# Two gated units: W2's product formed transposed, chunk ends moved into later chunks, weights loaded in pieces

**Profile.** The page is one execution under the profiler, slowest core; times in us unless marked ns, Lnnn a source line. Parts: engine busy times, 40 slices in busy tenths (PEclk is TensorE's granted clock), DMA queues, the critical chain, the costliest instruction groups (busy, mean ns, idle before and its releaser), DMA issues. The chain is left out here.

```text
span 5154.3 us, 82911 instructions
## 1 busy us (share of the span) xinstructions
PE 4152.3 (81%) x25572; PEld 2767.8 (54%) x25572; DVE 3103.4 (60%) x5268; ACT 2483.8 (48%) x4334; POOL 1586.5 (31%) x2192
## 2 busy tenths in 40 slices
PE   4799999753999994749999997586996977699687
PEld 2444444343999992324444442465665756466465
DVE  1788878441444543748778674595663459656344
ACT  1377777612545541217767665234553433355333
POOL 1232323124000005011111111377881037688200
PEclk9699999976999997859989788798998989899788
DMA  7321321122121113361422221334541023444111
GB/s 227 40 33 31 52 36 33 51 100 104 49 85 52 65 36 119 122 116 25 65 43 45 43 43 42 129 122 152 157 152 50 29 80 120 136 152 154 50 37 37
DMA packets 323308, 413.94 MB, mean 80 GB/s; under 512 B 40804, under 2 KB 232162, under 8 KB 319133
## 3 DMA queue, kind: packets, MB, share of 16 engines
q1 hardware_dynamic: 274812, 257.43, 15.7%
q0 software_dynamic: 43552, 148.12, 13.5%
q10 hardware_dynamic: 4608, 4.20, 0.2%
HBM read 252.57 MB, written 156.19 MB: 79 GB/s over the span
## 5 line engine op out<-in xcount | busy, mean ns | idle before, releaser
L600 DVE TENSOR_REDUCE G_mpart<-G_pm 128x1 f32<-128x512 f32 (+3 forms) x1024 | 618.7, 652 | 223.4 <-PE G_pm L489 216.3
L600 DVE TENSOR_REDUCE B_mpart<-B_pm 128x1 f32<-128x512 f32 (+3 forms) x1024 | 618.4, 652 | 153.7 <-PE B_pm L489 145.9
L579 ACT ACTIVATE G_p<-G_psc 128x1024 f32<-128x1024 f32 (+1 forms) x576 | 532.7, 976 | 155.7 <-PE G_psc L526 154.2
L579 ACT ACTIVATE B_p<-B_psc 128x1024 f32<-128x1024 f32 (+1 forms) x576 | 532.3, 977 | 131.1 <-PE B_psc L526 129.3
L489 PE MATMUL G_pm<-G_ks,G_qs 48*128 48x512 f32 (+3 forms) x1664 | 468.9, 426 | 109.3 <-DMA G_ks<-G_one 58.8
L489 PE MATMUL B_pm<-B_ks,B_qs 48*128 48x512 f32 (+3 forms) x1664 | 451.9, 408 | 74.6 <-DMA B_ks<-B_one 41.8
L489 PEld LDWEIGHTS G_pm<-G_ks,G_qs 48*128 48x128 f32 x1664 | 255.7, 215 | 431.8 <-DVE G_mpart L600 210.6
L1849 POOL TENSOR_SCALAR J_pr<-J_pr,J_rc 128x256 f32<-128x256 f32 x512 | 462.5, 915 | 40.7 <-DVE J_rc L1987 38.3
L489 PEld LDWEIGHTS B_pm<-B_ks,B_qs 48*128 48x128 f32 x1664 | 240.7, 200 | 383.7 <-DVE B_mpart L600 216.8
L504 PE MATMUL G_po<-G_p,G_v 128*32 128x512 f32 (+3 forms) x2560 | 328.9, 596 | 0.1
L526 PE MATMUL G_psc<-G_qs,G_ks 50*128 50x512 f32 (+3 forms) x1280 | 309.0, 420 | 9.6 <-issue 7.1
(11 more groups left out here) (302 smaller groups left out, 8167.1 us busy)
## 6 DMA issues: line engine op xcount, KB each, us to landing
J_v<-lve SPq DMA_DIRECT2D x64, 520.0 KB, 3.8
J_k<-lkT SPq DMA_DIRECT2D x64, 512.0 KB, 4.9
lve<-I_v SPq DMA_DIRECT2D x64, 260.0 KB, 2.1
lqT<-I_tT SPq DMA_DIRECT2D x64, 256.0 KB, 2.4
lkT<-I_tT SPq DMA_DIRECT2D x64, 256.0 KB, 2.8
J_q<-lqT SPq DMA_DIRECT2D x64, 256.0 KB, 3.9
ein<-Z_z SPq DMA_DIRECT2D x8, 1228.0 KB
E_xin<-ein POOLq DMA_DIRECT2D x8, 1152.0 KB, 6.2
```

What stands on the lines that cost most here:

```text
L579: act.activation(p[:, t % PSLOTS, 2 * pr:2 * pr + 2, span(t)], psc[:, 2 * pr:2 * pr + 2, span(t)], ACT.Exp, scale=SC).then_inc(e_done[pr], 1)
L600: dve.tensor_reduce(mpart[:, heads[0] % 2, a:z, qb, kc], pm[slots[e]][:, 0:len(heads) * w].rearrange("p (h k) -> p h k", k=w), AX, ALU.max ...
```

**Timings so far.**

| | us |
|---|---|
| time, median of 3 runs | 5179.93 (5146.67 to 5185.18) |
| profiled execution, its own time | 5155.78 |
| span in its trace | 5154.3 |
| TensorE busy | 4152.3 (81%) |
| VectorE busy | 3103.4 (60%) |
| ScalarE busy | 2483.8 (48%) |

**Computes.**

```python
def _layer(x, wqkv, qs, ksc, wo, lg, lb, w1, b1, w2, b2):
    ...
    x = x + o @ wo
    h = shift_token(x)
    mu = h.mean(-1, keepdims=True)
    var = h.var(-1, keepdims=True)
    h = (h - mu) / jnp.sqrt(var + 1e-05) * lg + lb
    h = h @ w1 + b1
    a, g = jnp.split(h, 2, axis=-1)
    h = a * jax.nn.gelu(g, approximate=False)
    x = x + h @ w2 + b2
    return x
```

**Modification.** Pieces that are only renamed, removed without a successor, or set-up of semaphores are cut.

```diff
...
-        bb = sb("bb", [P, D], F32)
+        bb = sb("bb", [P, KC], F32)
...
-        y = sb("y", [P, SUB, D], F32)
+        yT = sb("yT", [P, KC, CH], F32)
...
-        pO = [ctx.enter_context(nc.psum_tensor(f"{tag}pO{i}", [P, CH], F32)) for i in range(2)]
...
+        pO = ctx.enter_context(nc.psum_tensor(f"{tag}pO", [P, KC, CH], F32))
...
-        def skewed(eng, first, body):
-            first(0)
-            with eng.Fori(0, NCK // 2 - 1) as m:
+        def skewed(eng, body):
+            body(0, 0, 0, 0, 2)
+            body(1, 0, 1, 1, 2)
+            with eng.Fori(1, NCK // 2 - 1) as m:
                 for u in range(2):
-                    body(m * 2 + u, m, u, True)
-            body(NCK - 2, NCK // 2 - 1, 0, True)
-            body(NCK - 1, NCK // 2 - 1, 1, False)
-        def chunks(eng, body):
-            with eng.Fori(0, B) as b:
-                with eng.Fori(0, CPB // 2) as pair:
-                    for u in range(2):
-                        body(b * CPB + pair * 2 + u, b, pair * 2 + u, b * (CPB // 2) + pair, u)
+                    body(m * 2 + u, m, u, 2, 2)
+            body(NCK - 2, NCK // 2 - 1, 0, 2, 1)
+            body(NCK - 1, NCK // 2 - 1, 1, 2, 0)
...
+            def load(n):
+                wait_apart(pool, n_done, n, fence)
+                row = first_row(n)
+                pool.dma_start(h[:, n % 2, :, 0:P], xp[row + 1:row + 1 + CH, 0:P].rearrange("(s p) c -> p s c", p=P)
+                               ).then_inc(h_in[n % 2], 16)
+                pool.dma_start(h[:, n % 2, :, P:D], xp[row:row + CH, P:D].rearrange("(s p) c -> p s c", p=P)
+                               ).then_inc(h_in[n % 2], 16)
+            def load_first(n):
+                wait_apart(pool, x_free, n, fence)
+                row = first_row(n) + 1
+                pool.dma_start(x0[:, n % 2], xp_first[row:row + CH, :].rearrange("(s p) c -> p s c", p=P)
+                               ).then_inc(x0_in[n % 2], 16)
+            load(0)
+            for dst, src in ((g_[:], lng), (b_[:], lnb), (ba[:], b1a), (bg[:], b1g), (bb[:], b2)):
                 pool.dma_start(dst, src).then_inc(c_in, 16)
+            load(1)
+            for n in range(NCK):
+                if n + 2 < NCK:
+                    load(n + 2)
                 if final:
+                    load_first(n)
+        @block.sync
+        def _(sp):
+            for kc in range(KC):
+                sp.dma_start(W1[:, kc], w1[kc * P:(kc + 1) * P, :]).then_inc(w1_in[kc], 16)
+            sp.dma_start(idf[:], ident).then_inc(id_in, 16)
+            sp.dma_start(W2[:, 0:FT - 1], w2[0:(FT - 1) * P, :].rearrange("(k p) n -> p k n", p=P)).then_inc(w2_in, 16)
+            sp.dma_start(W2[0:FLAST, FT - 1], w2[(FT - 1) * P:HIDF, :]).then_inc(w2_in, 16)
+            for n in range(NCK):
+                if final:
+                    sp.wait_ge(x_done, n + 2)
+                    dst = out[n * CH:(n + 1) * CH, :]
+                else:
+                    sp.wait_ge(y_done, n + 2)
+                    dst = xp_out[first_row(n) + 1:first_row(n) + 1 + CH, :]
+                sp.dma_start(dst.rearrange("(s p) c -> p s c", p=P), y2[:, n % 2]).then_inc(x_out[n % 2], 16)
+            for u in range(2):
+                sp.wait_ge(x_out[u], 16 * (NCK // 2) + 1)
 
...
+            def turn_back(n):
+                pe.wait_ge(yt_done, n + 2)
+                for s in range(SUB):
+                    for kc in range(KC):
+                        at = s % 2 * D + kc * P
+                        last = pe.transpose(pO[:, s // 2, at:at + P], yT[:, kc, s * P:(s + 1) * P], idf[:])
+                last.then_inc(b_mm, 1)
+            def body(n, m, u, prev, nxt):
                 pe.wait_ge(xt_done, n + 2)
                 for j in range(FT):
                     pe.wait_ge(hid_done, n * FT + j + 2)
                                 last = pe.matmul(bank[j % 2][0:r, :], W1p[pw][:, kc, off + j * P:off + j * P + r],
                                                  hT[px][:, kc], start=kc + i == 0, stop=kc == KC - 1 and i == 2)
                     last.then_inc(ag_mm, 1)
+                    if prev and j == 0:
+                        turn_back(n - 1)
                 if nxt:
                     turn(n + 1)
-                pe.wait_ge(lo_done, (n + 1) * FT + 3)
                 pe.wait_ge(y_done, n + 1)
-                for s in range(SUB):
-                    for j in range(FT):
-                        r = rows(j)
+                pe.wait_ge(w2_lo, 2)
+                for j in range(FT):
+                    r = rows(j)
+                    pe.wait_ge(lo_done, n * FT + j + 4)
+                    for kc in range(KC):
                         for i, (ph, pw) in enumerate(PARTS):
-                            last = pe.matmul(pO[s // 2][:, s % 2 * D:(s % 2 + 1) * D],
-                                             hid[ph][0:r, j, s * P:(s + 1) * P], W2p[pw][0:r, j],
-                                             start=j + i == 0, stop=j == FT - 1 and i == 2)
+                            last = pe.matmul(pO[:, kc], W2p[pw][0:r, j, kc * P:(kc + 1) * P], hid[ph][0:r, j],
+                                             start=j + i == 0, stop=j == FT - 1 and i == 2, skip_group_check=True)
                 last.then_inc(o_mm, 1)
-            skewed(pe, turn, body)
+            turn(0)
+            pe.wait_ge(w1_lo, 1 + KC)
+            skewed(pe, body)
+            turn_back(NCK - 1)
...
+            def copy_out(n):
+                act.wait_ge(o_mm, n + 2)
+                act.wait_ge(b_mm, n + 1)
+                for kc in range(KC):
+                    last = act.activation(yT[:, kc], pO[:, kc], ACT.Identity, bias=bb[:, kc:kc + 1])
+                last.then_inc(yt_done, 1)
+            def result(n, u):
+                act.wait_ge(y_done, n + 2)
+                act.activation(X[:, ds(n * SUB, SUB), :], y2[:, u], ACT.Copy).then_inc(xc, 1)
+            def body(n, m, u, prev, nxt):
                 for j in range(FT):
                     r = rows(j)
                     act.wait_ge(ag_mm, n * FT + j + 2)
                         act.wait_ge(o_mm, n + 1)
                     else:
                         high(n, j - 1)
-                    if nxt and j == 2:
-                        deviation(n + 1)
+                    if not final and prev and j == 3:
+                        result(n - 1, 1 - u)
                 high(n, FT - 1)
                 if nxt:
                     scaled(n + 1)
-                if final:
-                    act.wait_ge(var2, n + 2)
-                    act.activation(sd2[:], mv2[:, :, 1], ACT.Sqrt, bias=eps[:]).then_inc(sdd2, 1)
-                else:
-                    act.wait_ge(x_done, n + 2)
-                    act.activation(X[:, ds(n * SUB, SUB), :], y2[:, u], ACT.Copy).then_inc(xc, 1)
-            skewed(act, lambda n: first(), body)
+                copy_out(n)
+                if final and prev:
+                    deviation_out(n - 1)
+                if nxt == 2:
+                    deviation(n + 2)
+            act.wait_ge(w1_in[0], 16)
+            act.activation(W1p[0][:, 0], W1[:, 0], ACT.Copy).then_inc(w1_hi, 1)
+            act.wait_ge(eps_set, 2)
+            deviation(0)
+            act.wait_ge(w1_in[1], 16)
+            act.activation(W1p[0][:, 1], W1[:, 1], ACT.Copy).then_inc(w1_hi, 1)
+            act.wait_ge(c_in, 16 * 5)
+            scaled(0)
+            act.wait_ge(w2_in, 32)
+            for p_, f in W2_PIECES:
+                last = act.activation(W2p[0][p_, f], W2[p_, f], ACT.Copy)
+            last.then_inc(w2_hi, 1)
+            deviation(1)
+            skewed(act, body)
+            if final:
+                deviation_out(NCK - 1)
+            else:
+                result(NCK - 1, 1)
...
+            def take_out(n, m, u):
+                dve.wait_ge(b_mm, n + 2)
+                dve.wait_ge(x_out[u], m * 16 + 1)
+                if not final:
+                    dve.wait_ge(xc, n + 1)
+                dve.tensor_tensor(y2[:, u], pO[:].rearrange("p k (s c) -> p (k s) c", c=D), X[:, ds(n * SUB, SUB), :], ALU.add
+                                  ).then_inc(y_done, 1)
+            def add_first(n, m, u):
+                dve.wait_ge(y_done, n + 2)
+                dve.wait_ge(x0_in[u], m * 16 + 16)
+                dve.tensor_tensor(y2[:, u], y2[:, u], x0[:, u], ALU.add).then_inc(x_free, 1)
+            def stats_out(n, u):
+                dve.wait_ge(x_free, n + 3)
+                for s in range(SUB):
+                    last = dve.bn_stats(st2[:, s], y2[:, u, s])
+                link(last, st2_done, n + 2)
+                dve.sem_inc(fence, 1)
+                for s in range(SUB):
+                    last = dve.bn_aggr(mv2[:, s], st2[:, s])
+                last.then_inc(var2, 1)
+            def norm_out(n, u):
+                dve.wait_ge(sdd2, n + 2)
+                link(dve.reciprocal(rs2[:], sd2[:]), rs2_done, n + 2)
+                for s in range(SUB):
```

(148 more changed lines are left out.)

**Effect.** New time over old: 0.9684, so faster.

The kernel after takes 5014.9 us (median of 4 runs, 4998.09 to 5024.01); the kernel before took 5182.56 us in the 4 runs beside it (5146.67 to 5194.42). The ratio is 0.9684, 95% interval 0.963 to 0.9738: faster. The two profiled executions lie closer together, with spans of 5154.3 and 5011.4 us.

The account below looks back on a forecast made before the run. The prediction took the gated units' chain of waits, alternating between TensorE and the other engines, as the bound. Chunks giving 28 and 87 us back and starts 22 summed to -137 us: 5180 to about 5035 us, range 5005 to 5065.

Parts of the forecast that it names:

- some 8 us more off: Whole kernel: from 5180 us and a sum of -137 us to about 5035, since the median before lies high among its runs.
- VectorE's order bounds the second unit: Second unit: the chunk's end precedes the next gating and input load, so TensorE idles 3.65 us before one W1 group.
- A chunk of 28 us: Each chunk of both gated units after the change: W1 16.8, W2 8.4, two turns 2.1, sum 27.3; with small waits 28.
- small waits where ScalarE evicts and changes tables: Within each chunk: waits beside ScalarE's work, for which the 27.3 us sum was taken as 28.
- the rests of the units: Both units from their first W1 product: 229 and 237 us instead of 256.9 and 324.1, 28 and 87 back.
- The starts: Ahead of each unit's first W1 product: loading in pieces, W2 behind and h first, gives 19 us, 22 back in both.
- the wait for the whole hidden chunk: Ahead of W2's products in the units: they wait 2.06 us for the whole hidden chunk; after, W2 goes tile by tile.
- The way to slower: Gated units: TensorE, busy without a break, gets only half its clock; chunk about 55 us, about 5460 us; slower 0.01.

**Why the prediction was right.**

The prediction gave 5035 us, 5005 to 5065; 5014.9 us was measured. In the two profiled executions the units give back 143.4 us where the prediction summed 137. It then took some 8 us more off, since the 5180 us of the kernel before lay high among its three runs; with a fourth run that median rose to 5182.56, so this step did not come out.

**Main cause.** TensorE, the engine that sets the pace of the gated units, no longer stops between chunks. Before, it waited 52.0 us between the second unit's products (34.7 ahead of W1, 17.3 ahead of W2) and 19.2 us in the first; after, it waits for nothing from the first product to the last chunk's turn back. With the gaps went the half clock behind them: its busy time fell from 260.6 to 220.9 us in the second unit, at a granted clock of 0.86 and then 0.96. Some 4.6 us of that fall are the form of W2's product, since in its old form and almost without gaps TensorE was busy 225.5 us (clock 0.98). From the first W1 product on, the second unit is 90.8 us shorter, against 52.0 us of waits and 39.7 of busy time; the first is 32.7 us shorter, against 19.2 and 12.4; these two make up nearly all of it. By parts:

- W2's wait for the last hidden tile, put back at about its old length of 2.1 us (for which VectorE's statistics of a later chunk were moved behind that tile), costs 28.1 us in the first unit and 30.5 in the second: 17.7 and 19.9 us of gaps, and about 10 us each of products at half clock.
- The chunk's end in one piece ahead of the next gating costs the second unit 47.2 us: seven gaps, 35.6 us in all, and TensorE busy 13.5 us longer. This is too much for the old order, as the end there also waits for W2's result to be turned back; with h loaded early on the kernel before, the same seven gaps are 24.4 us.
- The shorter starts give 9.8 and 10.1 us (from a unit's first instruction to its first W1 product, 29.4 to 19.6 us and 29.9 to 19.8); this is read from the traces before and after, and no run undoes it.
- W2's transposed form gives 4.9 and 6.6 us, against a kernel with the old form that leaves out W2's bias and has those statistics behind the last tile.
- The early load of h, alone on the kernel before, gives the second unit 14.1 us.

In the first unit starts, W2's wait and form sum to 42.8 us of the 42.5 measured. That they meet so closely is partly luck: with h loaded early the first unit of the kernel before has the same waits, and yet takes 3.4 us more, since more products ran at half clock. In the second unit the five sum to 108.5 us of 100.9. The gaps of the chunk's end, 35.6 us where the old order had 24.4, would by themselves cover the excess of 7.6 us.

**VectorE's order bounds the second unit.** The prediction put TensorE's gap ahead of W1 down to the chunk's end standing ahead of the next gating. That holds: with the load of h moved alone the seven gaps behind the chunk ends stayed, and with the end put back alone they returned.

**A chunk of 28 us.** It was summed as 16.8 us for W1, 8.4 for W2, 2.1 for two turns, and 0.7 for small waits where ScalarE evicts and changes tables. Measured from one chunk's W2 to the next it is 27.2 us (4797.84 to 4988.24 us, over seven chunks of the second unit). The small waits don't occur: the gelu that TensorE's third tile waits for is done in time, though two table loads of 1.28 us stand ahead of it. W2 takes 8.8 us, 0.4 more than at W1's pace, and the turns occupy 0.8 us each, not their 1.04. So the rests of the units came out at 230.5 and 233.3 us from the first product, 32.7 and 90.8 us shorter, where 28 and 87 were expected. (The first is counted here to the next stage's first load, 263.2 us before; the prediction's 256.9 us ended 6.3 us earlier.)

**The starts.** 19 us each were expected and 19.6 and 19.8 measured; together 19.9 us came back instead of 22.

**What the prediction did not separate.** It named the wait for the whole hidden chunk at 2.06 us, which is 33 us over sixteen chunks, and went on by the sum for a chunk. Put back, that wait costs 58.6 us over both units, more than even the 47.2 us that putting the chunk's end back, which the prediction named first, cost the second unit. Of the 58.6 us 37.6 are gaps; the rest is mainly products at half clock behind them.

**The whole against the units.** By medians the change gives 168 us, 24 more than the units. The rest of the program, which no kernel here changes, took 4507.8 us in the profiled execution before and 4508.3 after, and between 4482.6 and 4542.0 us over eight traces. The 24 us lie within that spread, and no run ties them to the change. They are more than the 20 us by which the time came out under the forecast.

**The way to slower.** A TensorE held at half clock when it is kept busy did not appear: 0.97 and 0.96 were granted at 96% and 94% busy.

The Trainium skill, page "TensorE: Matmul & The Clock Gate", section "What's actually happening", says that the throttled clock is the default and activity releases it. The traces agree: at a unit's start the granted clock is 0.50 and the first W1 group takes 2.90 us, and from the third group on they take 1.54 to 1.66 us to the last chunk. The section "HAM oscillation — how this bites in real kernels" of the same page describes a loop in which a wait in each tile makes each next tile start cold; with the chunk's end put back ahead of the next gating the trace shows that, 2.93 and 2.76 us for the two groups behind a gap of 4.87 us.

**What to carry to other kernels.**

When one engine sets the pace, price a gap on it as the gap and the slow products behind it: here 37.6 us of gaps ahead of W2 cost 58.6. Let the consumer's last step need what the producer finishes last: a wait for the whole hidden chunk cost 28.1 and 30.5 us a unit, the older form of the products only 4.9 and 6.6. And judge a part of a change by the stretch that it acts in: 14 us won in one unit did not show in the whole time, whose untouched part alone varied by 59 us.

**What was not expected of the hardware.**

A gap as short as 2.15 us was at times enough for the half clock, and at times not. The kernel whose W2 waits for the whole hidden chunk, with the statistics of a later chunk behind it on VectorE, in two neighbouring chunks:

```profile
3970.99 10.40 PE L2185 MATMUL K_pO<-K_hid,K_W2p 128*128 128x512 f32 x36 [2.15 <-DVE K_hid L2301]
...
4002.22 8.85 PE L2185 MATMUL K_pO<-K_hid,K_W2p 128*128 128x512 f32 x36 [2.15 <-DVE K_hid L2301]
```

The same 36 products behind the same gap take 10.40 us once and 8.85 us the other time. With W2 in its old form and those statistics ahead of the last tile, a gap of 1.79 us did the same: the 57 products behind it took 12.59 us in one chunk and 8.22 in the next.
